# Fewer dummy products, a reordered start of the gated attention, and one residual split over two engines

## The edit

Of 18 dummy products ahead of the gated loop five stay, all at the very start (`WARM_UP`, which was used less three, is used whole). On TensorE both halves of the gated value rows now stand ahead of the first gated scores, and the key product (K, 0) stands between the first two gated scores. The residual of the first pair of `wk[0]` was one GpSimd instruction over both halves of the contraction; now GpSimd does one half and DVE the other, each over 128x256 elements. DVE's residual of the second pair moves from behind the second gated maxima to between the first and the second.

```diff
@@ -54,7 +54,7 @@
 FF = 1024
 FT = FF // P
 
-WARM_UP = 10
+WARM_UP = 5
 VSLOTS = 4
 PT_SLOTS = 4
 WSLOTS = 2
@@ -231,6 +231,7 @@
         wv_hi, wv_lo, wk_hi, wk_lo = [
             [sem(f"{n}{i}") for i in range(WSLOTS)] for n in ("wv_hi", "wv_lo", "wk_hi", "wk_lo")]
         wo_hi, wo_lo = sem("wo_hi"), sem("wo_lo")
+        wk_first_lo = sem("wk_first_lo")
         beta_done, kb_diff, kb_scaled, kb_hi, kb_lo, kb_in = [
             sem(n) for n in ("beta_done", "kb_diff", "kb_scaled", "kb_hi", "kb_lo", "kb_in")]
 
@@ -328,6 +329,8 @@
                 if n >= 2:
                     sp.wait_ge(wk_hi[(n - 2) % WSLOTS], split_count(n - 2, 2))
                     sp.wait_ge(wk_lo[(n - 2) % WSLOTS], split_count(n - 2, 2))
+                if n == 2:
+                    sp.wait_ge(wk_first_lo, 1)
                 sp.dma_start(wk_raw[:, n % 2, :], wk[n]).then_inc(d_wk[n % 2], 16)
 
             def load_beta(n):
@@ -430,6 +433,8 @@
             def project_k(p):
                 dst = take_bank((K, p))
                 n = p // 2
+                if p == 0:
+                    pe.wait_ge(wk_first_lo, 1)
                 pe.wait_ge(wk_lo[n % WSLOTS], split_count(n, 2 if n else p + 1))
                 for h in range(2):
                     for kt in range(KT):
@@ -465,7 +470,7 @@
 
 
             pe.wait_ge(consts, 1)
-            keep_warm(WARM_UP - 3)
+            keep_warm(WARM_UP)
             pe.wait_ge(ident_in_place, 1)
             for tt in range(TT):
                 pe.wait_ge(d_crows[tt], 16)
@@ -473,14 +478,12 @@
                     c = kt * SEQ + tt * P
                     mm = pe.transpose(o_ps[:, c:c + P], c_rows[:, tt, kt * P:(kt + 1) * P], ident[:, :])
             mm.then_inc(c_tr, 1)
-            keep_warm(4)
             for tt in range(TT):
                 pe.wait_ge(ln_xn, tt + 1)
                 for kt in range(KT):
                     mm = pe.transpose(context_bank(kt)[:, tt * P:(tt + 1) * P], c_n[:, tt, kt * P:(kt + 1) * P],
                                       ident[:, :])
             mm.then_inc(ln_tr, 1)
-            keep_warm(3)
 
             def query_rows():
                 pe.wait_ge(d_x, 16)
@@ -568,19 +571,20 @@
             gated_keys(0)
             query_rows()
             gated_keys(1)
-            keep_warm(2)
             gated_queries()
-            keep_warm(2)
             gated_rows(0)
+            gated_rows(1)
             gated_scores(0)
-            gated_rows(1)
             for k in range(1, G0 + 2):
                 if k >= 2:
                     transposes(k - 2)
                 if k == 1:
+                    pe.wait_ge(c_lo, 1)
+                    fill(GATED_FILL[k][:1])
                     gated_scores(k)
-                    pe.wait_ge(c_lo, 1)
-                fill(GATED_FILL.get(k, []))
+                    fill(GATED_FILL[k][1:])
+                else:
+                    fill(GATED_FILL.get(k, []))
                 if k < G0 and k != 1:
                     gated_scores(k)
                 if k >= 3 and k % 2 == 1:
@@ -1031,12 +1035,14 @@
             dve.tensor_scalar(maskb[:, :], maskb[:, :], 10.0, None, ALU.mult).then_inc(mask_ready, 1)
             mask_queries()
             dve.wait_ge(mask_ready, 1)
+            dve.wait_ge(wk_hi[0], 1)
+            dve.tensor_tensor(pair(wkL[:, 0], 0)[:, 1, :], pair(wk_raw[:, 0, :], 0)[:, 1, :],
+                              as_f32(pair(wkH[:, 0], 0)[:, 1, :]), ALU.subtract).then_inc(wk_lo[0], 1)
             gated_maxima(0)
-            gated_maxima(1)
             dve.wait_ge(wk_hi[0], 2)
-            dve.wait_ge(wk_lo[0], 1)
             dve.tensor_tensor(pair(wkL[:, 0], 1), pair(wk_raw[:, 0, :], 1), as_f32(pair(wkH[:, 0], 1)),
                               ALU.subtract).then_inc(wk_lo[0], 1)
+            gated_maxima(1)
             for k in range(G0):
                 if k >= 2:
                     gated_maxima(k)
@@ -1135,8 +1141,8 @@
                         V: (wv_raw, wvH, wvL, wv_hi, wv_lo), K: (wk_raw, wkH, wkL, wk_hi, wk_lo)}[kind]
                     pool.wait_ge(ready[n % WSLOTS], split_count(n, h + 1))
                     if (kind, n) == (K, 0):
-                        pool.tensor_tensor(pair(lo[:, 0], h), pair(raw[:, 0, :], h), as_f32(pair(hi[:, 0], h)),
-                                           ALU.subtract).then_inc(wk_lo[0], 1)
+                        pool.tensor_tensor(pair(lo[:, 0], h)[:, 0, :], pair(raw[:, 0, :], h)[:, 0, :],
+                                           as_f32(pair(hi[:, 0], h)[:, 0, :]), ALU.subtract).then_inc(wk_first_lo, 1)
                     else:
                         pool.tensor_tensor(half(flat(lo[:, n % WSLOTS]), h), half(raw[:, n % 2, :], h),
                                            as_f32(half(flat(hi[:, n % WSLOTS]), h)),
```

## The program it belongs to

```python
a = layer_norm(audio_kv, ln_gamma, ln_beta)                    # audio_kv = ctx, 256 x 256
Q, K, V = hidden @ Wq.T, a @ Wk.T, a @ Wv.T                    # 16 heads of 16
attn = softmax(where(mask, Q @ K.T * scale, -inf))
x = hidden + tanh(gate) * ((attn @ V) @ Wo.T)
for i in (1, 2):                                               # 16 heads of 128, one bias token more
    h = layer_norm(x, ln_scale[i], ln_offset[i])
    q, k, v = h @ wq[i] + bq[i], ctx @ wk[i] + bk[i], ctx @ wv[i] + bv[i]
    k, v = append(k, bias_k[i]), append(v, bias_v[i])
    x = x + softmax(q @ k.T / sqrt(128)) @ v @ wo[i] + bo[i]
h = layer_norm(x, ln_mlp_scale, ln_mlp_offset)
x = x + gelu(h @ w_fc1 + b_fc1) @ w_fc2 + b_fc2
```

## Where the time went without the edit

| | |
|---|---|
| time, median of 3 | 150.06 us (149.98 to 150.17) |
| profiled execution: its time, its span | 149.91 us, 148.1 us |
| spans of the 8 cores | 146.8 to 148.1 us |
| PE busy | 142.3 us, 96% |
| DVE busy | 104.0 us, 70% |
| ACT busy | 102.5 us, 69% |
| POOL busy | 72.3 us, 49% |
| chain that ended last | PE 80%, ACT 8%, DVE 6%, issue 4% |

### One profiled run, no edit

One profiled execution on the slowest core, in us unless ns is written; L12 is line 12 of the kernel. 1 busy time (PEld: TensorE's weight loads), 2 busy tenths in 40 slices (PEclk: granted clock), 3 DMA queues, 4 the chain that ended last, 5 costly groups with the idle time before them and its releaser, 6 DMA issues.

```text
span 148.1 us, 3333 instructions; the slowest of 8 cores (146.8 to 148.1 us)
## 1 busy us (share of the span) xinstructions
PE 142.3 (96%) x1104; PEld 130.0 (88%) x1104; DVE 104.0 (70%) x329; ACT 102.5 (69%) x278; POOL 72.3 (49%) x78
## 2 busy tenths in 40 slices
PE   7998998999999999999999999999999999999992
PEld 7986866778778999999999998998999999979892
DVE  2366785888565598968778956558989999843471
ACT  4555877987877589879767855865888666636650
POOL 4203459788350059838797950005869965300000
PEclk9999999999999999999999999999999999999999
DMA  4998893589697389896949953008866200000001
GB/s 91 208 262 280 292 262 138 148 287 244 191 288 200 104 238 217 242 255 190 275 156 252 331 175 98 0 0 219 268 141 229 73 0 4 0 0 0 4 0 35
DMA packets 9369, 23.69 MB, mean 160 GB/s; under 512 B 1216, under 2 KB 2368, under 8 KB 9096
## 3 DMA queue, kind: packets, MB, share of 16 engines
q1 hardware_dynamic: 9336, 23.45, 54.5%
q10 hardware_dynamic: 16, 0.03, 0.1%
HBM read 23.21 MB, written 0.26 MB: 158 GB/s over the span
## 4 chain that ended last, share of the span: by engine, by line
PE 80%; ACT 8%; DVE 6%; issue 4%; ACTq 0%; DVEq 0%
PE ring L275 9%; PE ring L450 8%; PE ring L277 8%; PE ring L276 8%; PE a_ps L622 8%; PE pt_ps L524 7%; PE sc L464 5%; ACT pr L763 4%; PE o_ps L275 3%; PE o_ps L277 3%; PE o_ps L276 3%; DVE pr L920 3%; PE ring L708 3%; PE sc L277 2%; PE sc L275 2%
## 5 line engine op out<-in xcount | busy, mean ns | idle before, releaser
L1149 POOL TENSOR_TENSOR woL<-wo_raw,woH 128x512 fp32r<-128x512 f32 x15 | 19.3, 1285 | 26.4 <-DVE woH L960 26.4
L1141 POOL TENSOR_TENSOR wvL<-wv_raw,wvH 128x512 fp32r<-128x512 f32 x16 | 21.2, 1339 | 11.2 <-ACT wvH L755 11.2
L920 DVE TENSOR_SCALAR_CACHE_REDUCE pr<-pr,rs 128x256 f32<-128x256 f32 x48 | 21.1, 477 | 0.8
L1141 POOL TENSOR_TENSOR wkL<-wk_raw,wkH 128x512 fp32r<-128x512 f32 x14 | 18.3, 1328 | 5.6 <-ACT wkH L755 5.6
L275 PE MATMUL ring<-ctxH,wkH 128*128 128x256 f32 x64 | 19.1, 298 | 0.0
L771 ACT ACTIVATE pt<-pt_ps 128x512 f32<-128x512 f32 x24 | 14.3, 594 | 5.6 <-PE pt_ps L524 5.4
L277 PE MATMUL ring<-ctxH,wkL 128*128 128x256 f32 x64 | 17.9, 279 | 0.0
L276 PE MATMUL ring<-ctxL,wkH 128*128 128x256 f32 x64 | 17.9, 279 | 0.0
L763 ACT ACTIVATE pr<-sc,nb 128x257 f32<-128x257 f32 x32 | 14.9, 478 | 4.0 <-DVE nb L913 3.9
L450 PE MATMUL ring<-hT,wq_raw 128*128 128x128 f32 x128 | 16.9, 275 | 0.0
L936 DVE SCALAR_TENSOR_TENSOR kL<-ring,kH 128x512 fp32r<-128x512 f32 x16 | 10.9, 689 | 7.5 <-ACT kH L778 7.5
(11 more groups left out here) (137 smaller groups left out, 379.2 us busy)
## 6 DMA issues: line engine op xcount, KB each, us to landing
wv_raw<-wv SPq DMA_DIRECT2D x8, 512.0 KB, 6.5
wq_raw<-wq SPq DMA_DIRECT2D x8, 512.0 KB, 6.1
wo_raw<-wo SPq DMA_DIRECT2D x16, 256.0 KB, 5.0
wk_raw<-wk SPq DMA_DIRECT2D x7, 512.0 KB, 6.0
beta<-beta_rows SPq DMA_DIRECT2D x8, 256.0 KB
w_s<-w SPq DMA_DIRECT2D x2, 1024.0 KB, 8.1
wk_raw<-wk SPq DMA_DIRECT2D x2, 256.0 KB, 6.2
w0o_s<-w0o SPq DMA_DIRECT2D x1, 512.0 KB, 8.4
```

The source lines that it names most:

```text
L920: t = dve.tensor_scalar(pr[:, s % 2, h, 0:SEQ], pr[:, s % 2, h, 0:SEQ], rs[:, s % 2, h:h + 1], None, ALU.mult, ALU.add, accum_out=told[:, ...
L1141: pool.tensor_tensor(half(flat(lo[:, n % WSLOTS]), h), half(raw[:, n % 2, :], h), as_f32(half(flat(hi[:, n % WSLOTS]), h)), ALU.subtract). ...
L1149: pool.tensor_tensor(half(flat(woL[:, n % 2]), h), half(wo_raw[:, n % 2], h), as_f32(half(flat(woH[:, n % 2]), h)), ALU.subtract).then_inc ...
```

## Measured

Change in run time: +0.7%.

The changed kernel took 151.11 us (median of 4, 151.0 to 151.45) against 150.12 us (149.98 to 150.23) for the kernel before: ratio 1.007, 95% interval 1.0052 to 1.0089, slower by about 1 us. The profiled execution after took 151.45 us, the longest of its four, and the one before 149.91 us, so the two profiles lie 1.5 us apart where the medians lie 1.0 us apart. In the other three executions after, the slowest core took 149.2 to 149.3 us.

A forecast was written before the change was run, and what follows sets the result against it. A chain through PE, ACT and DVE bounds the first 20 us, PE (96% busy) the rest. Gains of 1.3 + 0.44 less 0.3 make about 1.5 us: 150.06 to 148.5 us, 147.9 to 150.4 in 8 of 10.

The forecast's parts named there:

- The level rises early: PE's clock, first 20 us: taken as likelier, since PE still has work from 1.06 to 5.7 us with short gaps.
- The danger: PE's clock rising only at about 12 us: keys and queries double, ending at about 151.2 us; slower given 0.2.
- the price's own terms: Late rise at about 12 us: some 3 us lost on the chain against 1.5 won, ending at about 151.2.
- The keys start 1.3 us earlier: Entry of the gated loop: transposes end near 5.7, affine step starts about 6.1 instead of 7.36, gated keys 1.3 earlier.
- The four dummy records (two products) ahead of the queries give 0.44 us: Ahead of the gated queries: removing these four dummy records gains 0.44 us more.
- The value rows moved ahead cost 0.3 us, the key product and the residuals nothing: Around the first gated scores: value rows delay them about 0.3 us; second residual's move and key product counted as nothing.
- What is won or lost at the entry reaches the end: Behind the first 20 us: PE is the bound, 96% busy, so entry gains should mostly reach the end.
- the 1.5 us forecast: Whole kernel: 1.3 + 0.44 - 0.3 = about 1.5 us gained, 150.06 to 148.5; faster given 0.7.

## Afterwards

### Why the prediction was wrong

The main cause of the outcome is TensorE's clock. With the later dummy products gone, six of eight cores made all the gated keys at the low level, 0.51 us a record for the first four instead of 0.28, and got the high level only in or behind the queries. Between the slowest core of before and the slowest of after, the stretch from the first keys to the split of the queries grew from 3.56 to 5.61 us, +2.05. The keys started 0.13 us earlier, the new order gave 0.48 behind that, and the rest is equal within 0.1 us: 2.05 - 0.13 - 0.48 = +1.4, against 149.6 - 148.1 = 1.5 us of span (the medians lie 1.0 apart). Taking the thirteen dummy products alone out of the kernel before made it slower by the ratio 1.0113 (151.83 us); the new order alone with all dummies kept was faster, 0.9966. With three dummy products put back into the changed kernel, right behind the transposes of the normalised context, the ratio was 1.0017 (0.9979 to 1.0055).

Point by point:

- *The level rises early, "since PE still has work from 1.06 to 5.7 us with short gaps".* This is the step that failed: six of eight cores were still at the low level through all the keys. The danger was named and priced, 151.2 us with a rise at about 12 us, but held for the less likely case. That 151.11 was measured is in part luck: the price's own terms, 3 us lost against 1.5 won from 150.06, give about 151.6, and on the slowest core about 2.5 us was lost (5.61 us from keys to query split, against 3.12 on the core at the high level) and 1.05 won (0.13, 0.44 and 0.48 us). What PE did differs as follows. In the kernel before it worked without a gap from 1.06 us until the level rose, which was between about 4.0 and 6.6 us on the eight cores. With five dummy products every core had nothing on PE for 0.5 to 0.8 us between the two groups of transposes and for 0.8 to 0.9 us ahead of the keys, and two cores also ahead of or between the first transposes (0.2 to 0.4 us). Which of these gaps delays the rise wasn't separated; work in the last one alone (the three dummy products above) left the first keys at 0.46 to 0.48 us a record on six of eight cores, but all queries at the high level. The Trainium skill, "TensorE: Matmul & The Clock Gate", "What's actually happening", says that the slow state is the default, that activity releases it, and that the chip's look at activity runs freely and isn't reset by a kernel's start. The traces agree: in one execution of the kernel before, with the same gapless work on PE from 1.06 us on, one core had the high level at about 4.0 us and another only at about 6.5.
- *The slowest core counts.* The forecast took the rise as one event with one chance. It is one event on each of eight cores, and the time is that of the last. Even with one core at 146.0 us, the kernel was as slow as the core at 149.6.
- *The keys start 1.3 us earlier without the eight dummy records (four products) that hold the transposes.* Mis-sized for the slowest core: its keys started 0.13 us earlier. The hold was read on the slowest core of before, core 6, where the rise came late in those eight records and the keys began at 8.07; ACT was free 1.3 us before it got their input. On core 4 that was 0.4 us and on the other six under 0.1, as there the landing of the context rows and ACT's table load come last. Core 6 itself did start its keys 0.94 us earlier after (7.13). But the latest start after, 7.94, was core 4's, whose context rows landed at 4.70 us, and the median of all cores was 7.30 before and 7.32 after.
- *The four dummy records (two products) ahead of the queries give 0.44 us.* Right where the clock was high: on core 2 the stretch from keys to query split fell from 3.56 to 3.12. With the 14 early dummy products back and the four late ones still out, the clock stayed high on all cores of the profiled execution.
- *The value rows moved ahead cost 0.3 us, the key product and the residuals nothing.* For the three together the sign was wrong, and the size small: from the query split to the end of the gated part all cores need 31.9 us before and 31.4 to 31.5 after, a gain of 0.4. How it divides over the three moves wasn't measured.
- *What is won or lost at the entry reaches the end.* Right: from the end of the gated part to the last instruction, all cores of both kernels need 104.4 to 104.6 us.

What was on offer seems less than the 1.5 us forecast. The one core of the changed kernel that had the high level from the keys on gained 0.8 us (146.8 to 146.0). With seven dummy products at the start, three behind the second transposes and none between, the best execution was 149.53 us with all eight cores high at the keys, and the ratio 1.0024 (0.9991 to 1.0056) shows no gain. Seven cores of that execution took 147.0 us at most, against 148.1 before; the eighth, 147.7 us, was held by a late load.

### What to carry to other kernels

A dummy product is paid for by what it keeps fast, so before one is taken out, compare the length of the same record on every core and ask on which core the rise comes last; the slowest core decides. Judge dummies one group at a time: here the four products behind the rise kept nothing in the one execution profiled without them, and cost 0.5 us on five of its cores (34.6 us instead of 35.1 from the keys to the end of the gated part). Of the fourteen around the rise, taking out nine cost about 1.6 us (two executions with the fourteen took 149.29 and 149.74 us, the changed kernel 151.11). A saving read from the slowest core alone may be that core's alone: read the same start on all cores first.

### What the runs showed of the hardware

- The level of TensorE's clock is not always in the granted clock. Cores that had never risen showed 1.00 with records at twice their length (0.51 us instead of 0.28 for a key record); a core that had risen and fallen showed 0.50. It fell when the keys had just begun, behind 0.8 us with nothing on PE (from about 6.1 to 6.88 us); another core of the same execution kept the high level behind 0.9 us with nothing on PE. Over the eight executions of the two kernels with five dummy products, 13 of 64 cores showed a mean of 0.986 to 0.988; with all dummy products and the old order none lay under 0.998 in the 29 executions measured beside the experiments and compared with them.
- Splitting an element-wise operation over DVE and GpSimd bought little. On the slowest core after, GpSimd's half ran from 14.99 to 15.72 us; DVE's half was issued at 15.22 and ended at 16.00, 0.28 us after the other, and it took 0.78 to 0.79 us on all eight cores. GpSimd alone took 1.27 us for the whole in the kernel before, so by estimate 14.99 + 1.27 = 16.26 would have been its end: 0.26 us won. DVE alone took 0.69 us for 512 elements a partition. The Trainium skill, "SBUF — State Buffer", "Who interferes with whom", says that a DVE instruction with two inputs in SBUF contends with a GpSimd instruction that reads SBUF; the timeline agrees, with one half behind the other.
- A load can land late enough to undo an earlier start. In an execution with all cores at the high level at the keys, a load of 512 KB of value weights took 11.26 us on one core, which then ended at 147.7 us where the seven others took 146.1 to 147.0. In the profiled execution with fourteen dummy products the slowest core, 148.0 us, waited for a load of 11.37 us. Whether the earlier start makes the loads late isn't shown; on the eight cores of before such a load of value weights took up to 10.7 us with no such wait.
